# A new instruction order for attention and the delta heads, the first output projection moved into the last attention unit, and four identity matmuls

### Which function is being tuned?

```python
# x: (2, 1024, 256); 32 query heads of width 8, 8 key/value heads
q, k = rope(x @ Wq + bq), rope(x @ Wk + bk)
att = softmax(where(causal, q @ k.T / sqrt(8), -inf))
x = layernorm(x + (att @ v) @ Wo + bo)
x = layernorm(x + (silu(x @ w_gate * s_gate) * (x @ w_up * s_up)) @ w_down * s_down)
# delta attention, 16 heads of 128: q, k, v = silu(conv4(x @ W))
#   err = S k - v;  S = a S - b err k^T;  o = S q
x = layernorm(x + (norm(o) * sigmoid(x @ Wg)) @ Wo)
x = layernorm(x + relu(x @ sign(up).T * up_scale) @ sign(down).T * down_scale * out_scale)
```

### Which lines change?

Five things are edited. The order tables of both head loops are replaced: most entries keep their place in the repeating cycle, with the cut between stages moved, and some change places with neighbours. In VectorE's attention order the copy of the transposed maxima (turn.1) now comes ahead of the next unit's first maxima (s1.0), and TensorE's turn.1 ahead of the next unit's s1.0. In ScalarE's order for the delta heads silu.0 and silu.1 come ahead of tap.2.0 and tap.2.1. `project(0)`, the first output projection, is issued right behind the last unit's pv.11, ahead of the wait for ScalarE's copy of the output (`o_out`). Ahead of each of the weight tiles 12 to 15 of the last unit TensorE does one 128x128 matmul of the identity, whose result nothing reads. The orders of the engines left out below are changed in the same manner.

```diff
@@ -357,23 +357,23 @@
 
 ATT_ORDER = {
     "PE": """
-        E.st.28 E.pv.5 D.s1.17 E.st.29 E.st.30 E.st.31 D.s1.18 E.pv.6 E.st.32 E.st.33 D.s1.19 C.s1.0 E.st.34 E.st.35 E.pv.7 D.turn.1 E.st.36 E.st.37
-        E.pv.8 E.st.38 E.st.39 C.s1.1 D.st.0 D.st.1 C.s1.2 D.st.2 E.pv.9 D.st.3 C.s1.3 D.st.4 D.st.5 C.s1.4 E.pv.10 E.pv.11 D.st.6 C.s1.5 D.st.7
-        D.st.8 D.st.9 C.s1.6 D.pv.0 D.st.10 D.st.11 C.s1.7 D.st.12 C.s1.8 D.st.13 D.st.14 D.pv.1 C.turn.0 D.st.15 C.s1.9 D.st.16 D.st.17 C.s1.10
-        D.pv.2 D.st.18 D.st.19 C.s1.11 D.st.20 D.st.21 C.s1.12 D.pv.3 D.st.22 C.s1.13 D.st.23 D.st.24 D.st.25 C.s1.14 D.pv.4 C.s1.15 D.st.26 D.st.27
-        C.s1.16""",
+        D.s1.13 E.st.24 E.st.25 E.st.26 D.s1.14 E.pv.5 D.s1.15 E.st.27 E.st.28 E.st.29 D.s1.16 E.pv.6 E.st.30 D.s1.17 E.st.31 E.st.32 D.s1.18 E.pv.7
+        E.st.33 E.st.34 D.s1.19 E.st.35 E.pv.8 E.st.36 E.st.37 D.turn.1 C.s1.0 E.st.38 E.st.39 C.s1.1 D.st.0 D.st.1 C.s1.2 D.st.2 E.pv.9 C.s1.3
+        D.st.3 D.st.4 C.s1.4 E.pv.10 D.st.5 D.st.6 C.s1.5 E.pv.11 D.st.7 D.st.8 D.st.9 C.s1.6 D.pv.0 D.st.10 D.st.11 C.s1.7 D.st.12 C.s1.8 D.st.13
+        D.st.14 D.pv.1 D.st.15 C.s1.9 D.st.16 D.st.17 C.turn.0 D.pv.2 D.st.18 D.st.19 C.s1.10 D.pv.3 D.st.20 D.st.21 C.s1.11 C.s1.12 D.st.22 D.st.23
+        D.pv.4""",
...
     "DVE": """
-        B.s1.16 B.s1.17 B.s1.18 B.s1.19 B.nm A.s1.0 B.turn.1 A.s1.1 A.s1.2 A.s1.3 A.s1.4 A.s1.5 A.s1.6 A.s1.7 A.s1.8 A.turn.0 A.s1.9 A.s1.10 A.s1.11
-        A.s1.12 A.s1.13 A.s1.14 A.s1.15""",
+        B.s1.14 B.s1.15 B.s1.16 B.s1.17 B.s1.18 B.s1.19 B.nm B.turn.1 A.s1.0 A.s1.1 A.s1.2 A.s1.3 A.s1.4 A.s1.5 A.s1.6 A.s1.7 A.s1.8 A.s1.9 A.turn.0
+        A.s1.10 A.s1.11 A.s1.12 A.s1.13""",
...
@@ -588,6 +588,8 @@
 
             half, j, g, heads, off, _ = BANKS[x]
             p = n % NB
+            if n == UNITS - 1 and 12 <= x < 16:
+                keep_busy(nc, ps, ident, S1 + 1, 1)
             if x in (0, FIRST_HALF[1]):
                 pe.wait_ge(row_in[half][n % 2], ROW_IN * (n // 2 + 1))
             bank = PLACE["st", n, x] = ST + E_.slot("ST", 3, ("exp", n, x + 1))
@@ -889,7 +891,7 @@
     UP, DOWN, TURN_OUT, LOGITS = 2, (6, 0), 6, 2
     BEHIND = 3
     O_BANK = 0
-    AHEAD = (6, 34, 9)
+    AHEAD = (6, 34, 9, 11)
 
     DEN, SPREAD = (0, 4), (2, 6)
     den, HEADS = cst["den"], UNITS // KE * G
@@ -927,25 +929,26 @@
                              rec[:, n].rearrange("p c h -> p (c h)").unsqueeze(2).to_broadcast([P, TB * HEADS, D]), ACT.Copy).then_inc(widened, 1)
 
 
+    def project(pe, n):
+
+        if n == 0:
+            pe.wait_ge(ow.arrived, 32)
+        for k in range(KE):
+            pe.wait_ge(scaled, KE * n + k + 1)
+            for t in range(BT):
+                last = nc.tensor.matmul(ps[:, O_BANK + t // 2, (t % 2) * E:(t % 2 + 1) * E], yT[:, k, (n * BT + t) * P:(n * BT + t + 1) * P],
+                                        ow.wo[:, k, :], start=(k == 0 and t % 2 == 0), stop=(k == KE - 1), skip_group_check=True)
+        last.then_inc(projected, 1)
+
     ahead[("PE", "pv", AHEAD[0])] = lambda pe: turn_den(pe, 0)
     ahead[("ACT", "st", AHEAD[1])] = lambda act: widen(act, 0)
     ahead[("PE", "pv", AHEAD[2])] = lambda pe: spread_inverse(pe, 0)
+    ahead[("PE", "pv", AHEAD[3])] = lambda pe: project(pe, 0)
 
     def sync(sp):
         pass
 
     def tensor(pe):
-        def project(n):
-
-            if n == 0:
-                pe.wait_ge(ow.arrived, 32)
-            for k in range(KE):
-                pe.wait_ge(scaled, KE * n + k + 1)
-                for t in range(BT):
-                    last = nc.tensor.matmul(ps[:, O_BANK + t // 2, (t % 2) * E:(t % 2 + 1) * E], yT[:, k, (n * BT + t) * P:(n * BT + t + 1) * P],
-                                            ow.wo[:, k, :], start=(k == 0 and t % 2 == 0), stop=(k == KE - 1), skip_group_check=True)
-            last.then_inc(projected, 1)
-
         def turn(n):
 
             pe.wait_ge(o_norm.done, n + 1)
@@ -1006,7 +1009,6 @@
                                                 start=(k == 0 and i == 0), stop=(k == KE - 1 and i == 1))
             last.then_inc(uped, 1)
 
-        project(0)
         turn_den(pe, 1)
         keep_busy(nc, ps, ident, SPREAD[1], 16)
         turn(0)
@@ -1015,7 +1017,7 @@
             for c in range(NC):
                 up(n, c)
                 if n == 0 and c == 0:
-                    project(1)
+                    project(pe, 1)
                 if n + 1 < BLK and c == TURN:
                     turn(n + 1)
                 if n * NC + c >= BEHIND:
@@ -1290,19 +1292,19 @@
 
 ORDER = {
     "PE": """
-        L.pair.1 L.pair.2 O.w.1 E.proj.0.0.0 E.proj.0.0.1 X.ks.6 Y.o_turn O.s.1 S.k_turn.1 E.proj.0.1.0 X.w.6 E.proj.0.1.1 O.ks.2 S.y64 O.w.2 X.pw.6
-        X.s.6 O.s.2 S.z64 S.gate.0 O.ks.3 X.ks.7 S.gate.1 O.w.3 L.v_turn.0 X.w.7 S.y128 O.s.3 E.proj.1.1.0 E.proj.1.1.1 X.pw.7 O.ks.4 S.z128
-        L.k_turn.0 O.w.4 E.proj.2.0.0 O.s.4 L.v_turn.1 S.w.0 O.ks.5 E.proj.2.0.1 S.s.0 E.proj.2.1.0 O.w.5 E.proj.2.1.1 L.y32 S.ks.1 E.pair.0 Y.out
-        O.s.5 L.z32""",
+        O.w.1 E.proj.0.0.0 E.proj.0.0.1 X.ks.6 S.k_turn.1 O.s.1 Y.o_turn X.w.6 E.proj.0.1.0 O.ks.2 E.proj.0.1.1 S.y64 O.w.2 X.pw.6 X.s.6 O.s.2 S.z64
+        S.gate.0 O.ks.3 X.ks.7 S.gate.1 L.v_turn.0 O.w.3 X.w.7 S.y128 O.s.3 E.proj.1.1.0 E.proj.1.1.1 X.pw.7 O.ks.4 S.z128 L.k_turn.0 O.w.4
+        E.proj.2.0.0 O.s.4 L.v_turn.1 S.w.0 O.ks.5 E.proj.2.0.1 S.s.0 E.proj.2.1.0 E.proj.2.1.1 O.w.5 L.y32 S.ks.1 E.pair.0 Y.out O.s.5 L.z32
+        E.pair.1 E.pair.2""",
     "ACT": """
-        S.spread S.v_turn.1 L.tap.2.0 L.silu.0 X.w.5 L.tap.2.1 L.silu.1 S.y32 L.round Y.norm L.silu.2 O.w.1 L.blocks Y.o_turn E.tap.0.0 E.tap.0.1
-        X.w.6 S.y64 O.w.2 S.diag S.z64 O.w.3 X.w.7 X.pw.6 S.y128 E.tap.1.1 S.gate Y.og X.pw.7 L.v_turn.0 O.w.4 S.z128 X.round_wo S.w.0""",
+        L.round Y.norm S.v_turn.1 L.silu.2 O.w.1 L.blocks Y.o_turn X.w.6 X.round_wo E.tap.0.0 E.tap.0.1 S.y64 O.w.2 S.diag S.z64 O.w.3 S.gate X.pw.6
+        X.w.7 S.y128 E.tap.1.1 L.v_turn.0 Y.og O.w.4 S.z128 X.pw.7 S.w.0 L.spread E.silu.0 E.silu.1 E.tap.2.0 E.tap.2.1 O.w.5 L.y32""",
...
```

More of the change, by code:

```diff
@@ L365 @@
+        D.pv.4""",
     "ACT": """
-        E.st.22 E.o.0 E.st.23 E.st.24 E.st.25 E.st.26 E.st.27 E.st.28 E.st.29 E.st.30 E.st.31 E.st.32 E.st.33 E.st.34 E.st.35 E.st.36 E.st.37
-        E.st.38 E.st.39 D.st.0 D.st.1 D.st.2 D.st.3 D.st.4 D.st.5 D.st.6 E.o.1 D.st.7 D.st.8 D.st.9 D.st.10 D.st.11 D.st.12 D.st.13 D.st.14 D.st.15
-        D.st.16 D.st.17 D.st.18 D.st.19 D.st.20 D.st.21""",
+        E.o.0 E.st.21 E.st.22 E.st.23 E.st.24 E.st.25 E.st.26 E.st.27 E.st.28 E.st.29 E.st.30 E.st.31 E.st.32 E.st.33 E.st.34 E.st.35 E.st.36
@@ L369 @@
+        E.st.37 E.st.38 E.st.39 D.st.0 D.st.1 D.st.2 D.st.3 D.st.4 D.st.5 D.st.6 E.o.1 D.st.7 D.st.8 D.st.9 D.st.10 D.st.11 D.st.12 D.st.13 D.st.14
+        D.st.15 D.st.16 D.st.17 D.st.18 D.st.19 D.st.20""",
     "DVE": """
-        B.s1.16 B.s1.17 B.s1.18 B.s1.19 B.nm A.s1.0 B.turn.1 A.s1.1 A.s1.2 A.s1.3 A.s1.4 A.s1.5 A.s1.6 A.s1.7 A.s1.8 A.turn.0 A.s1.9 A.s1.10 A.s1.11
-        A.s1.12 A.s1.13 A.s1.14 A.s1.15""",
+        B.s1.14 B.s1.15 B.s1.16 B.s1.17 B.s1.18 B.s1.19 B.nm B.turn.1 A.s1.0 A.s1.1 A.s1.2 A.s1.3 A.s1.4 A.s1.5 A.s1.6 A.s1.7 A.s1.8 A.s1.9 A.turn.0
@@ L372 @@
+        A.s1.10 A.s1.11 A.s1.12 A.s1.13""",
     "POOL": """
-        D.hide.36 D.hide.37 D.hide.38 D.hide.39 C.hide.0 C.hide.1 C.hide.2 C.hide.3 C.hide.4 C.hide.5 C.hide.6 C.hide.7 C.hide.8 C.hide.9 B.cut.0
-        C.hide.10 C.hide.11 C.hide.28 C.hide.29 C.hide.30 B.v C.hide.31 C.hide.32 C.hide.33 B.cut.1 C.hide.34 C.hide.35""",
+        E.hide.9 E.hide.10 E.hide.11 D.cut.0 E.hide.28 E.hide.29 E.hide.30 E.hide.31 E.hide.32 E.hide.33 E.hide.34 E.hide.35 D.cut.1 E.hide.36
+        E.hide.37 E.hide.38 E.hide.39 D.hide.0 D.hide.1 D.hide.2 D.hide.3 D.hide.4 D.hide.5 C.v D.hide.6 D.hide.7 D.hide.8""",
@@ L375 @@
     "SP": """
-        D.move B.qk B.rows.0 B.rows.1""",
+        D.qk D.rows.1 E.move C.rows.0""",
 }
@@ L1300 @@
+        X.w.7 S.y128 E.tap.1.1 L.v_turn.0 Y.og O.w.4 S.z128 X.pw.7 S.w.0 L.spread E.silu.0 E.silu.1 E.tap.2.0 E.tap.2.1 O.w.5 L.y32""",
     "DVE": """
-        L.lanes Y.o_turn O.ks.2 S.k_turn.1 E.conv.0.0 X.s.6 O.s.2 E.conv.0.1 O.ks.3 X.ks.7 E.conv.0.2 O.s.3 X.pw.6 E.conv.1.0 O.ks.4 X.pw.7
-        E.conv.1.1 O.s.4 L.columns X.stats E.conv.1.2 O.ks.5 L.k_turn.0 L.turned S.s.0 E.decay E.conv.2.0 S.ks.1 E.conv.2.1 E.pair.0 E.conv.2.2
-        E.pair.1 O.s.5 E.pair.2 Y.out L.whole O.ks.6 S.s.1""",
+        L.lanes O.ks.2 Y.o_turn S.k_turn.1 E.conv.0.0 O.s.2 X.s.6 E.conv.0.1 O.ks.3 X.ks.7 E.conv.0.2 X.pw.6 O.s.3 O.ks.4 E.conv.1.0 E.conv.1.1
@@ L1304 @@
+        L.k_turn.0 O.s.4 X.pw.7 L.columns E.conv.1.2 X.stats O.ks.5 L.turned S.s.0 E.decay E.conv.2.0 S.ks.1 E.conv.2.1 E.pair.0 E.conv.2.2 E.pair.1
+        O.s.5 E.pair.2 Y.out L.whole O.ks.6 S.s.1""",
     "POOL": """
-        L.solve.2 L.solve.3 L.solve.4 E.scalars Y.og X.stats X.wo E.split L.qg E.solve.0 E.solve.1""",
```

(1 more changed line is left out.)

### What did one profiled run look like?

How to read it: one execution, slowest core, us unless ns; L and a number is a source line. 1 busy time by engine, 2 the same in 40 slices (tenths; PEclk the granted TensorE clock), 3 DMA queues, 4 the chain that set the end, 5 groups by cost and what they waited for, 6 DMA issues and landing times.

```text
span 826.5 us, 22294 instructions; the slowest of 8 cores (809.0 to 826.5 us)
## 1 busy us (share of the span) xinstructions
PE 747.4 (90%) x8803; PEld 540.5 (65%) x8803; DVE 601.9 (73%) x994; ACT 531.0 (64%) x1185; POOL 416.0 (50%) x978
## 2 busy tenths in 40 slices
PE   7998999999999999757689999999999999988975
PEld 3674333333324789646577888888888888877765
DVE  1787889988851656566578888888988888983335
ACT  1204888888887344334577788877888887875342
POOL 9033443445541134235545677667677766763122
PEclk9997999999999999987799999999999999997699
DMA  7262011110000000040211101222210222103000
GB/s 184 77 158 68 9 35 38 38 39 11 10 8 8 2 1 1 7 112 27 59 59 60 57 11 61 65 67 66 66 42 31 63 66 67 41 21 111 0 2 13
DMA packets 42712, 38.48 MB, mean 47 GB/s; under 512 B 9772, under 2 KB 36908, under 8 KB 42608
## 3 DMA queue, kind: packets, MB, share of 16 engines
q1 hardware_dynamic: 40972, 35.08, 15.2%
q10 hardware_dynamic: 1636, 1.97, 0.8%
HBM read 33.30 MB, written 2.36 MB: 43 GB/s over the span
## 4 chain that ended last, share of the span: by engine, by line
PE 24%; DVE 19%; POOL 5%; issue 5%; ACT 3%; DMA 2%; POOLq 0%; SPq 0%; DVEq 0%
DVE d_acc_kv L1932 8%; PE ps L1577 7%; DVE d_dec L1941 4%; PE ps L1709 3%; PE ps L1717 2%; PE ps L1696 2%; PE ps L1620 2%; DMA d_par<-in_dpar 2%; DVE d_ktok L1962 1%; POOL d_term L1525 1%; POOL d_inv L1532 1%; PE ps L1612 1%; DVE d_r_sb L1996 1%; PE ps L1677 1%; PE ps L1684 1%
## 5 line engine op out<-in xcount | busy, mean ns | idle before, releaser
L630 ACT ACTIVATE a_prob<-ps 128x512 f32<-128x512 f32 (+2 forms) x320 | 155.5, 561 | 61.0 <-PE ps L595 58.3
L659 DVE TENSOR_REDUCE a_mx<-ps 128x2 f32<-128x1024 f32 (+3 forms) x160 | 169.3, 1112 | 22.2 <-PE ps L577 17.9
L1577 PE MATMUL ps<-x1p,d_w_parts 128*128 128x512 f32 (+2 forms) x576 | 156.1, 397 | 20.4 <-DVE d_acc_kv L1932 18.7
L1932 DVE SCALAR_TENSOR_TENSOR d_acc_kv<-ps,d_par,d_acc_kv 128x1023 f32<-128x1023 f32 (+2 forms) x96 | 121.9, 1270 | 11.0 <-ACT d_acc_kv L1774 10.7
L1577 PEld LDWEIGHTS ps<-x1p,d_w_parts 128*128 128x128 f32 x576 | 97.1, 203 | 33.5 <-DVE d_acc_kv L1932 9.9
L530 POOL TENSOR_SCALAR_AFFINE_SELECT a_prob<-a_prob 128x128 f32<-128x128 f32 (+1 forms) x192 | 59.7, 326 | 76.1 <-ACT a_prob L630 73.6
L595 PE MATMUL ps<-q,k 51*128 51x512 bf16 (+2 forms) x320 | 81.2, 368 | 3.1 <-DVE a_mx L659 1.3
L609 PE MATMUL ps<-a_prob,a_v 128*32 128x512 f32 (+3 forms) x768 | 81.2, 502 | 2.5 <-POOL a_prob L530 2.3
L571 PE MATMUL ps<-k,q 48*128 48x512 bf16 (+3 forms) x384 | 68.2, 335 | 5.5 <-DVE a_mx L659 1.7
L1525 POOL TENSOR_TENSOR d_term<-d_lane,d_inv 128x24 f32<-128x24 f32 (+5 forms) x224 | 57.0, 254 | 17.6
L1532 POOL TENSOR_TENSOR d_inv<-d_inv,d_term 128x24 f32<-128x24 f32 (+5 forms) x224 | 56.3, 251 | 17.5
(11 more groups left out here) (252 smaller groups left out, 1657.1 us busy)
## 6 DMA issues: line engine op xcount, KB each, us to landing
d_wr<-in_dw SPq DMA_DIRECT2D x16, 512.0 KB, 6.0
d_abc<-scratch_alpha SPq DMA_DIRECT2D x16, 512.0 KB, 4.9
d_gb<-scratch_g SPq DMA_DIRECT2D x16, 128.0 KB, 3.0
d_wo<-in_wo SPq DMA_DIRECT2D x16, 128.0 KB
q<-a_nparts SPq DMA_DIRECT2D x96, 2.0 KB
x_tok<-in_x SPq DMA_DIRECT2D x2, 512.0 KB
d_acc_kv<-in_f_up SPq DMA_DIRECT2D x2, 512.0 KB, 4.1
l_h<-in_f_down SPq DMA_DIRECT2D x2, 512.0 KB, 5.8
```

Of the source, the lines that this page charges most:

```text
L630: inc(nc.scalar.activation(prob[:, y % PB, g:g + heads, off:], ps[:, PLACE["st", n, x], 0:heads * w].rearrange("p (h c) -> p h c", c=w), A ...
L659: inc(nc.vector.tensor_reduce(out, ps[:, bank:bank + 2, 0:heads * w].rearrange("p r (h c) -> p r h c", c=w), AX.X, ALU.max, negate=True), ...
L1577: last = nc.tensor.matmul(out, wp[g][:, k, i, :], xp[:, part, k, tokens], start=(k == 0 and j == 0), stop=(k == KE - 1 and j == 2))
L1932: inc(nc.vector.scalar_tensor_tensor(acc[i][:, d:], src, par[p][:, 4 * i + j:4 * i + j + 1], acc[i][:, d:], ALU.mult, ALU.add), "conv")
```

### How fast was the old version?

| | us |
|---|---|
| time, median of 3 runs | 824.71 (824.02 to 827.47) |
| the profiled execution | 828.24 |
| its span, slowest core (core 4) | 826.5 |
| its spans, all cores | 809.0 to 826.5 |
| PE busy | 747.4 (90%) |
| VectorE (DVE) busy | 601.9 (73%) |
| ScalarE (ACT) busy | 531.0 (64%) |
| GpSimd (POOL) busy | 416.0 (50%) |
| mean granted TensorE clock of core 4 | 0.959 |

### What happened to the run time?

The edit saved 1.3% of the run time.

The changed kernel takes 815.73 us (median of 4 runs, 814.66 to 828.17), the kernel before 826.09 us beside it (4 runs, 824.02 to 828.02). The ratio is 0.9867, 95% interval 0.9835 to 0.9899: 1.3% faster, 11 us. The run at 828.17 us had one half of the chip at a lower granted clock and is not in the ratio.

The account below looks back on a forecast made before the run. TensorE (PE) was taken to set the pace in both head loops. From 824.7 us, 1.5 for attention, 0.5 for the delta heads and 0.8 for the projection gave 821.9; predicted 822 us, between 815 and 830 in 8 cases of 10.

Parts of the forecast that it names:

- the new orders can only win back waits of PE: Both head loops: no matmul is removed, so gains come only from PE idle, about 7.6 us in attention, 5.4 in delta heads.
- Attention's new order: Attention head loop: of about 7.6 us of PE idle time in 197 us, 1.5 us would be won back.
- The delta loop: Steady 300 us of the delta heads: of about 5.4 us of PE idle time, 0.5 us would be won back.
- The moved projection: After the last attention unit: starts near 264.8 instead of 265.63 us, moving norm and feed-forward with it, 0.8 us less.
- The identity matmuls: Last attention unit: four matmuls stand where it waits for ScalarE, and cost nothing or some tenths.
- The way to the other side: VectorE idles 0.37 us per attention unit, 3 over eight; 0.15 lost per delta head; about 830 us. Slower by over 0.5%: 0.20.
- The half clock at 70 to 75 us: Where the first exponentials start: the first unit's order hardly changes there, so the half clock was expected to stay.

### Why was the prediction right or wrong?

The forecast was 822 us, between 815 and 830; measured were 815.73 us. The direction was right, although "faster by over 0.5%" had been given a chance of only 0.35, less than "within 0.5%". That the time lies inside the range, by 0.7 us, is luck: the sum was 2.8 us where the medians moved by 10.4 us, and the largest term was not in it.

**The main cause, missing from the sum: TensorE no longer runs out of program at the end of the delta heads.** In the kernel before, a 16 KB piece of TensorE's program was read 12.8 to 14.0 us behind the start of the last delta unit's solve (GpSimd's part of a delta head) on 7 of 8 cores, behind the last layer's weight loads issued at 9.9 us. TensorE stood for 1.3 to 2.7 us in the middle of a step, and on 5 cores the granted clock fell to the lower level (0.50) within 11 us of the gap, on one for 24 us. The end part, from the start of that solve to the last layer, took 61.4 us on the median core and 66.9 on the slowest; after, 56.2 and 56.6. With the new delta order alone the gap was gone on all cores, the end part 55.9 us, and the kernel took 816.52 us against 825.53. With only the loads started late, and every order as before, no gap of over 0.3 us was left and the end part took 56.5 us; there the median core gained 4.8 us over all runs (818.4 to 813.6), while the kernel's own time, 0.9962 with an interval of 0.9907 to 1.0017, does not show it clear of noise. With all of the attention part alone the gap stayed on 8 of 8. So the order of the delta heads brought most of the gain, and the collision of the loads with the read of the program is the largest thing it removed: by the kernel with the late loads about 5 us, where the median core gained 7.6 us with the new delta order alone (817.7 to 810.1 over all runs). The step that failed is "the new orders can only win back waits of PE" (TensorE's matmul side), priced from the steady stretches alone. The trace before already showed a granted clock of 0.75 in the window of 740 to 770 us, which stands in no term of the sum.

**Attention's new order: 1.5 us forecast, 3 us measured.** Six steady units took 143.6 us before and 140.5 after, and 140.7 with the attention part alone: 0.5 us for each unit. Right in kind, half in size. The way was not that of the forecast, which took it out of PE's idle time: over the six units that was 5.5 us before and 6.1 after, and it is PE's modelled busy time that fell, from 138.1 to 134.4 us. What the new order shortened is not shown further.

**The delta loop: 0.5 us forecast, 2.2 us measured** from the first solve to the last (359.2 to 357.0; 357.3 with the delta order alone). The size is uncertain: the four kernels with the old delta order had 357.9 to 360.9 us there, the three with the new one 357.0 to 357.3. The forecast's bound was read too low as well. It took 0.72 us idle in 40 from one window, the second busiest of seven; all seven from 460 to 740 us in that trace have 9.8 us of idle time in 280, which makes 10.5 us in 300 and not 5.4.

**The moved projection: 0.8 us forecast, 0.9 us measured** (3.9 to 3.0 us from the last output copy to its end). Right in kind and size, as far as the projection itself goes. That what stands behind it moves with it in full is not shown: from the projection to the first delta solve the median was 107.2 us before and 107.6 after, and 108.1 with the attention part alone.

**The identity matmuls: "nothing or some tenths" forecast, 1.5 us measured.** Alone they raised the shortest last unit from 21.2 to 22.7 us, and the whole change without them had it at 21.5 us on the best core where with them it was 23.1. The forecast had them in a place where the unit waits for ScalarE. With them ScalarE waits for TensorE there, 0.92 us in one place, which without them is not in the trace (core 0 after, ScalarE's exponentials):

```profile
243.52 3.04 ACT L632 ACTIVATE a_prob<-ps 128x512 f32<-128x512 f32 x6 [0.92 <-PE ps L597]
```

No trace shows that they keep the clock up: in the profiled executions the granted clock fell in the last unit on 5 of 8 cores after and on 1 of 8 in the changed kernel without them, and with the old orders on 5 of 8 with them and on 5 of 8 without.

**The way to the other side,** VectorE idling over the transpose of the maxima, 3 us over eight units: the 0.37 us wait was still there for the last unit, but the steady units became shorter, so it cost nothing that shows. The second half of that case, 0.15 us lost in each delta head, did not come: the delta heads did not become longer.

**The half clock at 70 to 75 us** was forecast to stay and stayed (0.50).

**What stays open:** what sets the moment at which TensorE asks for the piece. With idle DMA engines it was read at 11.4 to 11.5 us with the old order, and with the new one at 7.3 to 10.4 us. It is not the count of instructions: 16 more with the old order left it late, 16 fewer with the new order left it in time. It is not TensorE's pace in the last unit either. With TensorE's own order changed and those of the other engines not, 4 cores read it at 7.6 to 8.2 us and 4 at 13.3 to 13.8, while TensorE's record 16,836 started at 8.0 to 8.1 us on all of them. What happened on a core before the last unit may decide it; no run separates that. So the new order's early read is measured on every core of three kernels, but why it is early is open.

### What carries over to other kernels?

Look at how the span divides into stages on every core, not only on the slowest: a stage that varies by 10 us between cores that run the same program can hide a stall that comes on some of them only, and a low stretch of the clock behind it. "issue" in the middle of a run of equal instructions, always at the same instruction, with a late transfer on the instruction queue 2 to 3 us ahead of its end, was here a program that came late. It is worth trying to keep large loads that nobody needs yet out of the places where an engine runs through many short instructions. And as the slowest core sets the time, removing such a stall can pay only when it is gone from all of them: with the gap gone from 4 of 8 cores the kernel took what it took before (0.9992). Idle time in one busy window does not bound what a new order can gain.

### What did the runs show of the hardware that was not expected?

- A 16 KB read of the program can wait behind data loads: with the old delta order it came 11.4 to 11.5 us into the end part on idle DMA engines, and 12.7 to 14.5 us on 23 of 24 cores behind two 512 KB loads issued at 9.9 us (10.8 us on the other), with gaps of TensorE of 1.3 to 3.3 us.
- There was no deep stock of program in hand. On core 4 of the kernel before, the previous piece was read 0.1 us behind the start of the solve, with record 16,590 of TensorE's at work; it ran dry at record 17,083, fewer than 500 recorded instructions later.
- A gap of 1.3 to 2.7 us was followed by a granted clock of 0.50 for under 4 us on three cores, 14 us on one and 24 us on another, on which PE was busy 23.25 of the 24 us.
